# Splitting expert weights in a mixture-of-experts stage: w2 rounded ahead of the eviction, w3 and w2 subtracted behind the token split

**Profile.** The page is one execution under the profiler, slowest core; times in us unless marked ns, Lnnn a source line. Parts: engine busy times, 40 slices in busy tenths (PEclk is TensorE's granted clock), DMA queues, the critical chain, the costliest instruction groups (busy, mean ns, idle before and its releaser), DMA issues.

```text
span 1421.0 us, 23906 instructions
## 1 busy us (share of the span) xinstructions
PE 1303.1 (92%) x7287; PEld 970.8 (68%) x7295; DVE 859.6 (60%) x1458; ACT 428.6 (30%) x639; POOL 394.6 (28%) x492
## 2 busy tenths in 40 slices
PE   7998898979999899979998999999999999999991
PEld 3554455534554455458887888899999999898891
DVE  2443687578676877698757886533443354647434
ACT  1123134411442243523220011323232233535323
POOL 1022002400150013300010682344444344444342
PEclk9898999999999999989999999999999999999996
DMA  8351334306222434420010140644554455769647
GB/s 288 92 141 46 121 88 136 89 12 197 76 76 74 134 80 115 159 69 30 30 60 30 45 152 30 191 82 82 143 138 75 82 140 140 186 161 290 137 90 260
DMA packets 89227, 162.37 MB, mean 114 GB/s; under 512 B 8480, under 2 KB 29472, under 8 KB 89072
## 3 DMA queue, kind: packets, MB, share of 16 engines
q1 hardware_dynamic: 72640, 121.83, 27.7%
q0 software_dynamic: 16448, 38.81, 13.9%
HBM read 112.11 MB, written 48.50 MB: 113 GB/s over the span
## 4 chain that ended last, share of the span: by engine, by line
PE 71%; DVE 13%; issue 7%; DMA 4%; ACT 3%; POOL 1%; SPq 0%; DVEq 0%; ACTq 0%; POOLq 0%
PE psR L1165 12%; PE psUA L1065 12%; PE psUB L1065 12%; PE psY L1072 9%; PE psR L1072 5%; PE psOT L1286 4%; PE psR L1255 4%; PE psST L1269 3%; PE psTX L1048 2%; PE psTH L1081 2%; PE psR L1179 2%; DVE nm L1690 1%; PE psR L1257 1%; DVE xs L1606 1%; DVE xs L1591 1%
## 5 line engine op out<-in xcount | busy, mean ns | idle before, releaser
L1065 PE MATMUL psUA<-w_s,xgT 128*128 (+1 forms) x1260 | 233.5, 335 | 7.9 <-DVE psTH L1664 3.8
L1065 PE MATMUL psUB<-w_s,xgT 128*128 (+1 forms) x1260 | 219.8, 324 | 0.0
L1065 PEld LDWEIGHTS psUA<-w_s,xgT 128*128 128x128 f32 x1260 | 204.7, 192 | 14.1 <-issue 5.2
L1065 PEld LDWEIGHTS psUB<-w_s,xgT 128*128 128x128 f32 x1260 | 205.9, 189 | 0.0
L873 POOL DMA_INDIRECT sx_d<-yg,dst_i x72 | 115.9, 1609 | 267.2 <-ACT yg L955 216.3
L917 ACT ACTIVATE silg<-psUA 128x352 f32<-128x352 f32 x105 | 48.6, 463 | 397.8 <-PE psUB L1065 397.8
L1072 PE MATMUL psY<-w_s,hgT 128*128 (+3 forms) x612 | 160.1, 406 | 0.0
L834 POOL TENSOR_SCALAR_AFFINE_SELECT pT<-pT 128x128 f32<-128x128 f32 (+1 forms) x192 | 61.5, 337 | 307.8 <-ACT pT L995 307.5
L1497 DVE SCALAR_TENSOR_TENSOR hg<-silg,cws,psUB 128x352 f32<-128x352 f32 x73 | 42.3, 579 | 169.1 <-ACT silg L917 169.1
L1690 DVE TENSOR_REDUCE nm<-psR 128x1 f32<-128x128 f32 (+3 forms) x256 | 113.3, 485 | 44.9 <-PE psR L1257 41.1
L1072 PEld LDWEIGHTS psY<-w_s,hgT 128*128 128x128 f32 (+1 forms) x612 | 111.3, 190 | 22.0
(11 more groups left out here) (246 smaller groups left out, 1922.4 us busy)
## 6 DMA issues: line engine op xcount, KB each, us to landing
room<-in_L_ffn_w_dram SPq DMA_DIRECT2D x32, 704.0 KB, 5.9
scr_d<-qhl SPq DMA_DIRECT2D x32, 512.0 KB, 3.8
qst<-scr_d SPq DMA_DIRECT2D x48, 256.0 KB, 4.1
kst<-scr_d SPq DMA_DIRECT2D x48, 256.0 KB, 6.1
room<-in_L_ffn_w_dram SPq DMA_DIRECT2D x16, 512.0 KB, 6.3
xt<-in_x_dram SPq DMA_DIRECT2D x4, 1024.0 KB, 7.5
xr<-in_x_dram SPq DMA_DIRECT2D x4, 1024.0 KB, 5.0
breg<-in_fside_BxS2xS_dram SPq DMA_DIRECT2D x4, 1024.0 KB, 8.4
```

Of the source, the lines that this page charges most:

```text
L1065: mm = pe.matmul(t[:, 0:F], xgT[:, par, a_, c * P:(c + 1) * P], w[:, buf, b_, c, :], start=(c == 0 and n == 0), stop=(c == C - 1 and n == ...
```

**Old kernel.**

- time, median of 3 runs: 1426.05 us (1425.56 to 1426.28)
- the profiled execution: 1422.76 us, span 1421.0 us
- TensorE busy over the span: 1303.1 us (92%)
- TensorE busy, 1000 to 1100 us (routed tiles): 99.92 us of 100
- TensorE and VectorE busy, 1200 to 1300 us: 96.36 and 63.20 us of 100
- TensorE's waits for a semaphore, 880 to 1385 us: hg 4.4 us in 4, gathered tokens 3.1 us in 1, xgT 1.9 us in 8
- subtractions of weights, 880 to 1400 us: 41, median 1624 ns

**Task.**

```python
x = _layernorm(x + attn(x, ...))
x = _layernorm(x + xattn(x, ...))
# experts: cw holds the weights of the 4 chosen experts of each token
h = silu(einsum('td,edh->teh', xf, w1)) * einsum('td,edh->teh', xf, w3)
y = einsum('teh,ehd,te->td', h, w2, cw)
z = silu(xf @ sw1) * (xf @ sw3) @ sw2
x = _layernorm(x + y + z)
```

**Patch.** In a tile in which weights are split, ScalarE rounds w2 before it evacuates the down product of the tile before (both wait for that product), and VectorE subtracts w1 alone ahead of the gated product; w3 and w2 are subtracted behind the split of the next tokens (`low_x`) and ahead of the copies of hgT (`turned`). The semaphore that counted w1 and w3 together becomes two, and TensorE awaits w3 inside `up`, ahead of its w3 half.

```diff
@@ -631,8 +632,8 @@
                     sp.wait_ge(s_who, 1)
                 e = sp.value_load(who_i[0:1, q:q + 1], min_val=0, max_val=E - 1)
                 downs = sp.value_load(who_i[0:1, E + q:E + q + 1], min_val=1, max_val=E + SH)
-                ups = sp.value_load(who_i[0:1, 2 * E + q:2 * E + q + 1], min_val=2, max_val=2 * (E + SH))
-                sp.wait_ge(s_wlo, ups)
+                sp.wait_ge(s_w1lo, downs)
+                sp.wait_ge(s_w3lo, downs)
                 sp.wait_ge(s_wup, 32 * (q + SH))
                 apart(sp)
                 weights(sp, s_wup, [(w1_r[:, par], w1_v[:, bass.ds(e, 1)]), (w3_r[:, par], w3_v[:, bass.ds(e, 1)])])
...
@@ -938,15 +939,14 @@
                 if not is_last(j, RT):
                     high_x(j + (NT + 1), 1 - par)
                 after = tile_facts(act, j + 1) if j + 1 < RT else None
+
+                act.wait_ge(s_dn, j + NH)
+                if_first(act, facts, split, DOWN)
                 if not is_first(j):
                     evacuate(j - 1, 1 - par)
-                if is_first(j):
-                    act.wait_ge(s_dn, NH)
-                if_first(act, facts, split, DOWN)
                 return after
 
             def evacuate(j, par):
-                act.wait_ge(s_dn, j + (NH + 1))
                 if j >= 2:
 
                     act.wait_ge(s_sca, 16 * (j - 1))
...
@@ -1058,8 +1058,10 @@
                 pe.wait_ge(s_gat[place(j)], 16 * (j // 3) + 16)
                 transposed(place(j))
 
-            def up(par, buf):
+            def up(par, buf, both=None):
                 for t, w in ((psUA, w1_s), (psUB, w3_s)):
+                    if both is not None and w is w3_s:
+                        pe.wait_ge(s_w3lo, both)
                     for c in range(C):
                         for n, (a_, b_) in enumerate(SPLIT):
                             mm = pe.matmul(t[:, 0:F], xgT[:, par, a_, c * P:(c + 1) * P], w[:, buf, b_, c, :],
...
@@ -1142,9 +1145,9 @@
 
                 before, regs = state
 
-                pe.wait_ge(s_wlo, regs[0] * 2)
+                pe.wait_ge(s_w1lo, regs[0])
                 pe.wait_ge(s_xe, j + (NT + 1))
-                up(par, bass.ds(regs[1], 1))
+                up(par, bass.ds(regs[1], 1), regs[0])
                 after = registers(j + 1) if j + 1 < RT else None
                 if not is_last(j, RT):
                     gathered(j + 1)
...
@@ -1339,7 +1342,7 @@
                     raw, hi, lo = parts(buf)[n]
                     dve.wait_ge(s_whi, e * 3 + (n + 1))
                     apart(dve)
-                    dve.tensor_tensor(lo, raw, hi.bitcast(F32), ALU.subtract).then_inc(s_wlo if n in UP else s_w2lo, 1)
+                    dve.tensor_tensor(lo, raw, hi.bitcast(F32), ALU.subtract).then_inc((s_w1lo, s_w3lo, s_w2lo)[n], 1)
 
             def totals():
 
...
@@ -1528,15 +1530,15 @@
                     split(SH, 0, DOWN)
 
             def one(j, par, facts):
-                if_first(dve, facts, split, UP)
+                if_first(dve, facts, split, UP[0:1])
                 weighted(j)
                 if not is_last(j, RT):
                     low_x(j + (NT + 1), 1 - par)
                 if is_first(j):
                     summed(NT - 1, 1 - par)
                 after = tile_facts(dve, j + 1) if j + 1 < RT else None
+                if_first(dve, facts, split, UP[1:2] + DOWN)
                 turned(j + NH)
-                if_first(dve, facts, split, DOWN)
                 return after
 
 
```

More of the change, by code:

```diff
@@ L464, in decoder_layer @@
         total_f = se("total_f", [P, 1])
-        who_f = se("who_f", [P, 3 * E])
-        who_i = se("who_i", [1, 3 * E], I32)
+        who_f = se("who_f", [P, 2 * E])
+        who_i = se("who_i", [1, 2 * E], I32)
         stW = ctx.enter_context(ExitStack())
@@ L496, in decoder_layer @@
         s_cc = sem("s_cc")
-        NLOW, NPLACE = 47, 53
+        NLOW, NPLACE = 46, 52
         assert NT % FG == 0
@@ L513, in decoder_layer @@
         s_whi = sem("s_whi")
-        s_wlo = sem("s_wlo")
+        s_w1lo = sem("s_w1lo")
+        s_w3lo = sem("s_w3lo")
         s_w2lo = sem("s_w2lo")
@@ L1097, in half @@
                     if n == 0:
-                        pe.wait_ge(s_wlo, 2 * (s + 1))
+                        pe.wait_ge(s_w1lo, s + 1)
+                        pe.wait_ge(s_w3lo, s + 1)
                     if not (is_first(n) and s == 0):
@@ L1373, in order @@
                 link(dve.tensor_scalar(who_f[:, E:2 * E], jrow[:, 0:E, 0], 1.0, live[:, 2:3], ALU.add, ALU.min))
-                link(dve.tensor_scalar(who_f[:, 2 * E:3 * E], who_f[:, E:2 * E], 2.0, None, ALU.mult))
                 dve.tensor_copy(who_i[:, :], who_f[0:1, :]).then_inc(s_who, 1)
```

**Forecast.** TensorE was taken to bound the routed stage (quiet tile 6.74 us). Lone splits +2 us, run of three -0.75 us, run of four nothing: sum +1 to +1.5 us, so 1427.2 us, range 1423.8 to 1430.5.

**Effect.** The kernel needs nearly the same time, 0.5% more.

The changed kernel took 1428.64 us (median of 20 runs, 1424.30 to 1436.72), the kernel before 1423.53 us (median of 20 runs, 1411.45 to 1426.82). The medians are 5.1 us apart; the ratio over all runs is 1.005, 95% interval 1.0034 to 1.0067: slower, by some 7.1 us (0.5%). The profiled execution took 1432.17 us, span 1430.4 us.

The account below looks back on a forecast made before the run.

Parts of the forecast that it names:

- that term: In about six lone-split tiles, w3 and w2 ahead of the hgT copies make hgT 0.5 to 0.8 us late: +2 us in all.
- the run of three: In three successive tiles with splits, the second starts its follower near 1235.0 in place of 1235.77: -0.75 us.
- the run of four: In four successive tiles with splits, the same gain is lost again: w3 is freed 2 us later, the next load with it.
- the added wait: Inside TensorE's up product, the wait for w3 was claimed to be hidden behind queued matmuls; no cost counted.

**Why the prediction missed.**

**The main cause: the copies of hgT stand behind the subtraction of w2.** The forecast named this and had its sign right. With w2 alone put behind those copies the kernel took 1419.56 us, 0.29% faster than before, where the changed kernel is 0.5% slower; TensorE's waits for hgT went from 8.7 us to none and a tile with a lone split from 8.10 to 6.88 us.

**The step that failed is the size of that term.** The forecast said hgT would be 0.5 to 0.8 us late in a tile with a lone split (with no split in the tiles around it), +2 us in all. It was 1.16 us late by the wait, and the five lone splits of the middle and the end took 40.94 us in place of 35.69, 5.3 us more. The sum took w2 to be rounded where the eviction had begun, slightly ahead of the next up product. In fact the rounding started 0.44 us behind the start of that product, and it did so too when the eviction stood ahead of it again (1429.35 us for that kernel, hgT late by the same 1.16 us). Before and after the change alike it began some 0.52 us behind the end of the down product that both wait for, a time of branch, wait and register entries of ScalarE's queue, beside which the eviction runs. So this half of the change gave no time.

**That the forecast time lies near the measured one is luck.** The forecast of 1427.2 us stands on 1426.05 us for the kernel before and +1 to +1.5 us for the change. The kernel before took 1423.53 us by 20 runs, and the change cost some 7.1 us by the ratio.

**The three register loads were overlooked.** The forecast let VectorE go from the token split straight to w3. It stood 1.85 us: some 1.2 us in the loads, of 0.30 us each with register operations of 0.18 to 0.20 behind them, and 0.64 us in the branch, wait and register entries of the split itself. The Trainium skill, "Runtime: NRT & Kernel Launch", section "Instruction fetch mechanics", gives about 200 ns for one register in the loads that the runtime puts into a kernel; the trace shows 0.30 us for one of this kernel's own on VectorE, and with what follows it some 0.6. "Advanced Engine Details and Errata" of the Trainium skill, section "Control Flow Timing", gives about 108 ns for a compare-and-branch; here it took 0.06 us in VectorE's queue (median of 146 in the routed tiles). Before the change the loads passed while VectorE waited for the transposes. Moved ahead of the gated product they took 0.26 us off the lateness of hgT and came back as 1.94 us of idle time behind it, and the kernel took 1427.81 us, as much as with them in place.

**The gain in runs of splits was lost again.** The forecast had 0.75 us won in the run of three and nothing in the run of four; they lost 1.4 and 1.1 us. The reason given for the run of four, that weights would be loaded later, cost nothing in the changed kernel: ScalarE did not wait there for weights to land. The first tiles pay for late hgT, or for w3, which the tile right behind needs in its up product (2.8 us of waits, 3 times): 8.42 and 9.30 us in place of 6.95. The others together took no more than before, 15.5 us in place of 15.6 and 23.2 in place of 24.5. Part of the loads is exposed in them: VectorE stood 0.61 us ahead of w3 in a tile of 7.85. That the loads hold these tiles back was not shown, as the runs were not shorter with the loads moved.

**The first routed split was taken for one like the others.** Its two tiles took 7.39 + 11.23 us in place of 8.93 + 6.74, 2.9 us more. The first of them gained, as hg was no longer late; in the second the timeline of the changed kernel shows the down product waiting 2.53 us and then running slowly:

```profile
898.01 3.29 DVE L1345 TENSOR_TENSOR w_s<-room,w_s  x2 [2.46 <-issue]
...
902.66 3.70 PE L1074 MATMUL psY<-w_s,hgT 128*128 x9 [2.53 <-DVE hgT L1507]
```

The granted clock was 0.72 over 900 to 905 us, so at the lower level (1.2 in place of 2.4 GHz) for part of it, where it was 1.00 before, and the down product took 3.70 us in place of 2.34. Some 0.3 us more is that the transposes ahead of it started that much later, once their gathered tokens had landed. With the register loads moved the two tiles took 7.77 + 8.18 us, at a granted clock of 1.00 over 900 to 905 us.

**Not forecast either, and on the other side:** each quiet tile is 0.04 us shorter (6.690 us in place of 6.732). With the order of both engines put back and only the semaphores apart, that stayed (6.69 us), and the kernel took 1420.63 us, ratio 0.9972. The forecast was right that the added wait is hidden, but counted no gain. In the profiled executions the account is: lone splits +5.3, first routed split +2.9, runs of splits +2.5, the stretch just ahead of the first routed tile +1.2, the other 58 tiles -2.9, most of it the 0.04 us in each; together the 9.0 us by which the stage grew. In the stretch ahead of the first routed tile the granted clock over 880 to 890 us was 0.66 in place of 0.83, and a down product took 4.19 us in place of 3.31; why it fell for longer was not tried.

**What to carry to other kernels.**

Work moved off one critical input lands ahead of another: before moving it, take the slack of each consumer behind it (here 4.27 us from one up product to the next down product) and sum all that then stands ahead, queue entries of the engine too. Register loads and branches are free while their engine waits and are paid once it has work behind them (1.85 us here), so they belong where the engine would wait anyway. A bundle of changes can hide a part that pays: here the separate semaphores alone were worth 0.28% (interval 0.03 to 0.53%), and the orders around them took it and more; none of the orders tried was faster than the semaphores alone.

**What the runs showed of the hardware.**

- At a lone split a rounding on ScalarE that waits for the down product began 0.52 us behind the end of that product, or 0.44 us behind the start of the next up product, whether or not an eviction of 0.59 us stood ahead of it; the eviction put ahead of the branch and register entries began 0.05 us ahead of the start of that up product.
- With TensorE stopped for 2.53 us in the first routed split the granted clock was 0.72 over 900 to 905 us, partly at the lower level (1.2 GHz), and the down product, 3.70 us in place of 2.34, ran behind that stop. Stops of 1.16 us in lone splits left the granted clock at 1.00.
- Three value loads into registers held VectorE's queue for some 0.6 us each, 0.30 us of it the load itself; a compare-and-branch took 0.06 us.
- Replacing the one wait on a doubled count ahead of the up product by two plain waits, one of them inside it, took 0.04 us off each quiet tile (6.73 to 6.69 us). Whether the dropped multiplication or the place of the wait did that was not tried.
